# Layer 3 of a four-layer graph network: maxima by a forward and a reversed scan, targets' scores spread before the gather, 476 of 782 columns picked on TensorE in bf16 parts

**Trace summary.** One profiled execution on the slowest core, in us unless ns is written; L12 is line 12 of the kernel. 1 busy time (PEld: TensorE's weight loads), 2 busy tenths in 40 slices (PEclk: granted clock), 3 DMA queues, 4 the chain that ended last, 5 costly groups with the idle time before them and its releaser, 6 DMA issues. The chain is left out here.

```text
span 5708.4 us, 87699 instructions
## 1 busy us (share of the span) xinstructions
PE 3005.9 (53%) x17097; PEld 2503.6 (44%) x17098; DVE 3045.5 (53%) x8831; ACT 1392.8 (24%) x3748; POOL 3772.2 (66%) x4478
## 2 busy tenths in 40 slices
PE   5655445532666666666777752355555553566400
PEld 1444434421555555555667642344444442455300
DVE  6655555567322222225777764566665665677613
ACT  1000000001222221114777732233333333111000
POOL 1677777750477777777888800677777770777653
PEclk6766666666898989988999975555555555676655
DMA  2111111110233333333333302422222221100001
GB/s 58 43 49 50 50 50 50 50 35 6 65 96 93 95 94 95 94 96 81 85 84 85 84 4 25 76 50 50 50 50 50 50 48 5 21 2 2 13 24 34
DMA packets 379480, 305.84 MB, mean 54 GB/s; under 512 B 100340, under 2 KB 337476, under 8 KB 378806
## 3 DMA queue, kind: packets, MB, share of 16 engines
q0 software_dynamic: 97504, 164.55, 11.7%
q1 hardware_dynamic: 277844, 139.69, 10.8%
q10 hardware_dynamic: 4098, 1.25, 0.1%
HBM read 235.55 MB, written 72.90 MB: 54 GB/s over the span
## 5 line engine op out<-in xcount | busy, mean ns | idle before, releaser
L500 POOL DMA_INDIRECT rows<-table,idxs x1250 | 1238.1, 990 | 391.8 <-issue 267.2
L535 POOL DMA_INDIRECT messages<-mrow,pidx x830 | 865.6, 1043 | 331.0 <-issue 235.4
L672 PE MATMUL PS<-rows,onehot 128*128 128x129 f32 x1660 | 340.8, 376 | 495.5 <-DMA rows<-table,idxs 384.1
L672 PEld LDWEIGHTS PS<-rows,onehot 128*128 128x128 f32 x1660 | 300.7, 275 | 521.6 <-issue 514.2
L500 POOL DMA_INDIRECT mrow<-table,idxs x420 | 444.0, 1057 | 116.0 <-issue 90.3
L500 POOL DMA_INDIRECT edge<-table,idxs x400 | 390.7, 977 | 110.9 <-issue 75.1
L1334 DVE TENSOR_TENSOR ACC<-ACC,PS 128x129 f32 x830 | 240.7, 290 | 357.8 <-PE PS L672 240.3
L1472 DVE TENSOR_SCALAR mrow<-pay 128x10 f32 (+1 forms) x166 | 27.3, 165 | 754.2 <-DMA messages<-mrow,pidx 754.2
L751 PE MATMUL PS<-ident,onehot 128*128 128x128 f32 x830 | 219.6, 302 | 386.2 <-DVE onehot L1342 383.7
L1342 DVE TENSOR_TENSOR onehot<-iota,dst_rel 128x640 f32<-128x640 f32 x500 | 410.1, 820 | 15.8 <-PE PS L788 1.5
L812 PE MATMUL PS<-Hn,turned 128*128 x1680 | 232.8, 286 | 164.4 <-ACT turned L1075 162.7
(11 more groups left out here) (417 smaller groups left out, 8370.8 us busy)
## 6 DMA issues: line engine op xcount, KB each, us to landing
edge<-in_edge_attr_dram SPq DMA_DIRECT2D x830, 64.0 KB
rows<-table,idxs POOLq DMA_INDIRECT x1250
rows<-messages SPq DMA_DIRECT2D x280, 66.0 KB
mrow<-messages SPq DMA_DIRECT2D x280, 66.0 KB, 1.9
pay<-messages SPq DMA_DIRECT2D x280, 66.0 KB, 1.9
messages<-mrow,pidx POOLq DMA_INDIRECT x830
mrow<-table,idxs POOLq DMA_INDIRECT x420
edge<-table,idxs POOLq DMA_INDIRECT x400
```

The costliest lines, as they stand in the source:

```text
L500: nc.gpsimd.indirect_dma_start(rings[h // 2][:, j % R, 0:width], None, table[:, :], bass.IndirectOffsetOnAxis(idxs[:, j:j + 1], 0)).then_i ...
L535: nc.gpsimd.indirect_dma_start(messages[:, :], bass.IndirectOffsetOnAxis(pidx[:, j:j + 1], 0), mrow[:, j, :], None, bounds_check=E - 1, oo ...
L672: last = nc.tensor.matmul(seg_ps(h, q), onehot[:, h * H + q, :], rows[:, h * H + q, 0:129], start=True, stop=True)
```

**Starting point.**

- median of 3 runs: 5703.58 us (5701.64 to 5704.63)
- profiled execution, its own time: 5710.23 us
- span of its profile: 5708.4 us
- mean granted TensorE clock: 0.706 of full speed
- busy over the span: GpSimd (POOL): 3772.2 us (66%)
- VectorE (DVE): 3045.5 us (53%)
- TensorE matmul (PE), weight load (PEld): 3005.9 us (53%), 2503.6 us (44%)
- ScalarE (ACT): 1392.8 us (24%)

**Reference program.**

```python
# h = relu(layernorm(x)); weight 128x128 in 4 heads of 32
h = (h @ weight).reshape(N, 4, 32)
row, col = src, dst
x_i, x_j = h[row], h[col]
alpha = einsum('ehc,hc->eh', x_i, att[0, :, :32]) + einsum('ehc,hc->eh', x_j, att[0, :, 32:])
alpha = where(alpha >= 0, alpha, 0.2 * alpha)
amax = segment_max(alpha, col)
e = exp(alpha - amax[col])
s = segment_sum(e, col)
alpha = e / (s[col] + 1e-16)
out = segment_sum(x_j * alpha[:, :, None], col)   # x_j belongs to the target itself
x = x + out.reshape(N, 128)
```

**Modification.**

- The table of scores in DRAM has one row of 8 floats a node, and is written with one contiguous stretch a partition.
- The starts and ends of the segments are computed in layer 1, the continuation flags of the edges in layer 2.
- The target scores of the nodes are scattered to the segments' starts (49 indirect DMAs) while the projection runs and ahead of the gather, and spread along the edges by four scans at the end of the loop; the first segment of a partition takes its start value from one more indirect DMA.
- The fetch runs in 17 iterations: 18 columns by indirect DMA in batches of 6, and 28 columns (5, 5, 5, 4, 5, 4) on TensorE. The one-hots are bf16, and the scores are split into three bf16 parts that three matmuls add up; the picked values lie as head by block, so that the sum over blocks runs over neighbouring elements.
- The maximum of each segment comes to each of its edges on chip, by a forward scan and a reversed scan with a carry in both directions, in place of the way through DRAM and the nodes.
- The sums' scan no longer runs twice: a carry is added where the first segment of a partition goes on. The sums are brought to the nodes in 7 groups of 7 blocks, and each group is scaled, added and stored as it comes.

```diff
 STEPS = -(-TILES // HB)
 SC = -(-E // P)
 SREST = E - (P - 1) * SC
-SG = -(-SC // (2 * R)) * 2 * R
-ITERS3 = SG // (2 * R)
+ITERS3 = 17
+BATCH3 = 6
+MINE3 = (5, 5, 5, 4, 5, 4)
+FETCH3 = 3 * BATCH3
+PICK3 = sum(MINE3)
+FETCHED = ITERS3 * FETCH3
+LAST = 7
 EPS = 1e-5
 IN_RANGE = "a pair's tile is a count cut off at the last tile, and its block the rest of the pair's number"
 
...
-        table3 = nc.dram_tensor("table3", [NB * P, 4], F32, kind="Internal").ap()
+        table3 = nc.dram_tensor("table3", [P * NB, 8], F32, kind="Internal").ap()
         messages = nc.dram_tensor("messages", [E, ROW], F32, kind="Internal").ap()
         score2 = nc.dram_tensor("score2", [NB * P], F32, kind="Internal").ap()
-        seg_max = nc.dram_tensor("seg_max", [P * SC, 4], F32, kind="Internal").ap()
         seg_sum = nc.dram_tensor("seg_sum", [P * SC, 4], F32, kind="Internal").ap()
-        seg_fill = nc.dram_tensor("seg_fill", [P * SC, 8], F32, kind="Internal").ap()
+        seg_fill = nc.dram_tensor("seg_fill", [P * SC, 4], F32, kind="Internal").ap()
 
...
-            sp.wait_ge(s_p3c, 2 * GROUPS)
-            sp.dma_start(table3.rearrange("(b j) f -> j b f", j=P), SN[:, :, 0:4]).then_inc(s_tab[3], 16)
             sp.wait_ge(s_zero, 1)
             sp.dma_start(seg_fill.rearrange("(p i) f -> p i f", i=SC), fill).then_inc(s_fillz, 16)
-            sp.wait_ge(s_scanned, 1)
-            sp.dma_start(seg_max.rearrange("(p i) f -> p i f", i=SC), MX[:, :, :]).then_inc(s_segmax, 16)
+            sp.wait_ge(s_p3c, 2 * GROUPS)
+            sp.dma_start(table3.rearrange("(j b) f -> j b f", b=NB), SN[:, :, :]).then_inc(s_tab[3], 16)
             sp.wait_ge(s_filled, 16 * BLOCKS)
             sp.dma_start(fill, seg_fill.rearrange("(p i) f -> p i f", i=SC)).then_inc(s_fillback, 16)
-            sp.wait_ge(s_scanned, 2)
-            sp.dma_start(seg_sum.rearrange("(p i) f -> p i f", i=SC), MX[:, :, :]).then_inc(s_segsum, 16)
-            sp.wait_ge(s_xnew[3], 1)
-            sp.dma_start(out[0:(BLOCKS - 1) * P, :].rearrange("(b j) f -> j b f", j=P), X[:, 0:BLOCKS - 1, :]
-                         ).then_inc(s_out, 16)
+            sp.wait_ge(s_summed, 1)
+            sp.dma_start(seg_sum.rearrange("(p i) f -> p i f", i=SC), UP[:, :, :]).then_inc(s_segsum, 16)
+            for g in range(LAST):
+                sp.wait_ge(s_xnew[3], g + 1)
+                full = LAST if g < LAST - 1 else LAST - 1
+                at = LAST * g
+                sp.dma_start(out[at * P:(at + full) * P, :].rearrange("(b j) f -> j b f", j=P), X[:, at:at + full, :]
+                             ).then_inc(s_out, 16)
             sp.dma_start(out[(BLOCKS - 1) * P:N, :], X[0:TAIL, BLOCKS - 1, :]).then_inc(s_out, 16)
-            sp.wait_ge(s_out, 32)
+            sp.wait_ge(s_out, 16 * (LAST + 1))
...
-            pool.wait_ge(s_scan, 64)
-            pool.wait_ge(s_tab[3], 16)
-
-            staged()
-            stage(idxs[:, 0:H], scan_idx, 0)
-
-            def scores(i):
-                for h in range(2):
-                    gather(table3, i, h, scan_idx, 3, s_got3, 4, (g4,))
-            repeat(pool, ITERS3, scores, idx_steps)
-
-
-
-            pool.wait_ge(s_segmax, 16)
-            for b in range(BLOCKS):
-                nc.gpsimd.indirect_dma_start(mx_node[:, b, :], None, seg_max[:, :],
-                                             bass.IndirectOffsetOnAxis(end_idx[:, b:b + 1], 0)
-                                             ).then_inc(s_mxnode, 16)
-            pool.wait_ge(s_fill, 1)
             pool.wait_ge(s_fillz, 16)
             for b in range(BLOCKS):
+                if b % 2 == 0:
+                    pool.wait_ge(s_p3c, b // 2 + 1)
                 nc.gpsimd.indirect_dma_start(seg_fill[:, :], bass.IndirectOffsetOnAxis(start_idx[:, b:b + 1], 0),
-                                             fill_node[:, b, :], None, bounds_check=E - 1, oob_is_err=False
+                                             SN[:, b, 4:8], None, bounds_check=E - 1, oob_is_err=False
                                              ).then_inc(s_filled, 16)
+
+            pool.wait_ge(s_tab[3], 16)
+            nc.gpsimd.indirect_dma_start(start_sj, None, table3[:, :], bass.IndirectOffsetOnAxis(start_row, 0)
+                                         ).then_inc(s_startsj, 16)
+            staged()
+
+            def stage3(at, k):
+
+                pool.sem_inc(s_idle, 1)
+                idx_steps(nc.gpsimd.tensor_copy(idxs[:, BATCH3 * k:BATCH3 * k + BATCH3],
+                                                fetch_idx[:, bass.ds(at, BATCH3)]))
+            stage3(0, 0)
+
+            def scores(i):
+                for k in range(3):
+                    if not first(i):
+                        pool.wait_ge(s_row3[k], 16 * BATCH3 * i)
+                        pool.wait_ge(s_got3, 3 * i - 2 + k)
+                        pool.sem_inc(s_idle, 1)
+                    staged()
+                    for j in range(BATCH3 * k, BATCH3 * k + BATCH3):
+                        if j == BATCH3 * k + BATCH3 - 1:
+
+                            if k == 2:
+                                pool.wait_ge(s_row3[0], 16 * BATCH3 * (i + 1))
+                            elif not first(i):
+                                pool.wait_ge(s_row3[k + 1], 16 * BATCH3 * i)
+                            stage3(FETCH3 * i + BATCH3 * k + BATCH3, (k + 1) % 3)
+                        nc.gpsimd.indirect_dma_start(g8[:, j, :], None, table3[:, :],
+                                                     bass.IndirectOffsetOnAxis(idxs[:, j:j + 1], 0)
+                                                     ).then_inc(s_row3[k], 16)
+            repeat(pool, ITERS3, scores, idx_steps)
+
+
             pool.wait_ge(s_segsum, 16)
             for b in range(BLOCKS):
                 nc.gpsimd.indirect_dma_start(sum_node[:, b, :], None, seg_sum[:, :],
                                              bass.IndirectOffsetOnAxis(end_idx[:, b:b + 1], 0)
-                                             ).then_inc(s_sumnode, 16)
+                                             ).then_inc(s_sumnode[b // LAST], 16)
...
+            def turn3(i, u):
+
+                n = V * i + u
+                pe.wait_ge(s_oh3, n + 1)
+                if not (first(i) and u == 0):
+                    pe.wait_ge(s_turned3, n)
+                for q in range(MINE3[u]):
+                    last = nc.tensor.matmul(PS[6 + q // 4][:, q % 4 * P:q % 4 * P + P], onehotb[:, u % 2 * H + q, :],
+                                            identb[:, :], start=True, stop=True)
+                last.then_inc(s_turn3, 1)
+
+            def pick3(i, u):
+
+                n, h = V * i + u, u % 2
+                pe.wait_ge(s_turned3, n + 1)
+                if not (first(i) and u < 2):
+                    pe.wait_ge(s_took3, n - 1)
+                for q in range(MINE3[u]):
+                    for k in range(3):
+                        last = nc.tensor.matmul(spread_ps(h, q), twb[:, h * H + q, :],
+                                                parts[:, k].rearrange("p f b -> p (f b)"), start=(k == 0), stop=(k == 2))
+                last.then_inc(s_sel3, 1)
+
+            def scores(i):
+                for u in range(V):
+                    turn3(i, u)
+                    at = earlier(i, u, 1)
+                    if at:
+                        pick3(*at)
+            pe.wait_ge(s_carry, 2)
+            repeat(pe, ITERS3, scores)
+            pick3(ITERS3 - 1, V - 1)
...
+            step(v.tensor_copy(parts[:, 0], mine))
+            step(v.tensor_tensor(rest, mine, parts[:, 0], ALU.subtract))
+            step(v.tensor_copy(parts[:, 1], rest))
+            step(v.tensor_tensor(rest, rest, parts[:, 1], ALU.subtract))
+            step(v.tensor_copy(parts[:, 2], rest))
...
-            def select(i, h):
-
-                dve.wait_ge(s_sel3, 2 * i + h + 1)
+
+            v.memset(pref01[:, 0:1], 1.0)
+            step(v.tensor_tensor_scan(pref01[:, 1:SC], cont[:, 1:SC], cont[:, 1:SC], 1.0, ALU.mult, ALU.mult))
+            v.memset(sufneg[:, SC - 1:SC], 1.0)
+            step(v.tensor_tensor_scan(sufneg[:, SC - 2::-1], cont[:, SC - 1:0:-1], cont[:, SC - 1:0:-1], 1.0, ALU.mult,
+                                      ALU.mult))
+            v.tensor_scalar(prefneg, pref01, -1.0, 1e38, ALU.add, ALU.mult)
+            step(v.tensor_scalar(sufneg, sufneg, -1.0, 1e38, ALU.add, ALU.mult))
+            one, join = pref01[:, SC - 1:SC], cont[:, 0:1]
+            step(v.tensor_copy(join01, join.to_broadcast([P, 4])))
+            step(v.tensor_scalar(whole01, join01, one, None, ALU.mult))
+            step(v.tensor_tensor(ends4, join01, whole01, ALU.subtract))
+            step(v.tensor_scalar(ends4, ends4, -1.0, 1e38, ALU.add, ALU.mult))
+            step(v.tensor_scalar(join4, join01, -1.0, 1e38, ALU.add, ALU.mult))
+            v.tensor_scalar(whole4, whole01, -1.0, 1e38, ALU.add, ALU.mult).then_inc(s_carry, 1)
+            dve.wait_ge(s_carryp, 1)
```

(219 more changed lines are left out.)

165 lines of the change are left out of this document (81 added, 84 removed).

**After the run.** Faster: a run takes 4.6% less time than it did.

| | before | after |
|---|---|---|
| median | 5703.18 us (5701.64 to 5704.63, 4 runs) | 5438.08 us (5434.04 to 5441.76, 4 runs) |
| ratio to before | | 0.9537, 95% interval 0.9525 to 0.9548 |
| span of the profiled execution | 5708.4 us | 5432.2 us |
| mean granted TensorE clock | 0.706 | 0.719 |

What follows compares the result with a forecast made beforehand. Layer 3 was taken as bound twice: GpSimd's gathers pace the loop, then a serial tail of 330 us follows. Loop's end with last picks and fill scans 5270, tail 145, moved tables 5: 5420 us, range 5380 to 5470.

Steps and rivals of the forecast that it cites:

- The tail: Behind layer 3's loop: maxima and fill no longer go through DRAM, so 145 us instead of 330.
- the carries: In layer 3's tail: the carries of the scans were to take 12 us.
- the twelve corrections by column: In layer 3's tail: twelve corrections by column were to take 16 us.
- The loop: Layer 3's fetch: 306 gathers at 1.28 us are 392 us instead of 518; taken as 400 us with both engines nearly full.
- the 8 us above 392: Layer 3's loop: taken as 400 us, not 392, because VectorE's 22 to 24 us an iteration nearly equal GpSimd's 23.
- VectorE keeps up: Layer 3's loop: 28 picked columns at 0.77 us, 22 to 24 us with handoffs, against GpSimd's 23 us.
- the sum over 52 blocks: Layer 3's loop, on VectorE: the reduction falls from 1990 ns to about 1.25 us, 0.15 us less a column.
- The first step that missed: Ahead of layer 3: tables moved to earlier layers may cost 5 us there.
- The second step that missed: Before layer 3's loop: the scatter (49 issues, about 63 us) hides behind projection and table store; first gather stays near 4856 us.
- the last picks and the fill scans: End of layer 3's loop: with the last picks and four fill scans it was to end at about 5270 us.
- The way to be slower: Layer 3's loop: VectorE sets its length, 1.5 us a picked column, 714 us, total about 5735 us; chance of slower 0.02.

**Why the prediction was right, and where two of its steps missed.**

**The main cause.** The forecast was 5420 us (5380 to 5470), the measured time is 5438 us. The change made the kernel faster by 265 us of 5703 (ratio 0.9537), because it took serial waits out of layer 3's tail (177 us of the span) and indirect DMAs out of its loop (117 us). It lost some of that in layer 2, whose result came 25 us later. The mechanism of the tail and of the loop was forecast; two steps ahead of the loop were not as forecast, and that the sum came so close is in part because errors offset each other.

**The tail: three rounds of 49 indirect DMAs became one behind the loop.** The forecast took the tail from 330 to about 145 us behind a loop that ends with the last picks and scans; counted as the forecast does, from the first addition behind the last picks, it is 138.5 us (5293.7 to 5432.2), and from the last gather to the end 154.6 us where it was 331.8. Inside the 138.5 us two sizes were off: the carries took 5 us for the 12 forecast, and the twelve corrections by column 20 for 16. Each round is store, landing, 49 issues and the landing of the last, with VectorE waiting. With one such round put back between the two scans, its values unused, the tail grew by 67.9 us. The two rounds that left the tail (the maxima to the nodes; the fill to the edges, whose scatter now runs ahead of the loop) are then about 136 of the 177 us; in the trace of the kernel before they take 133.4 us. The grouped end is some 20 more: with one group again, 32.5 us passed behind the last gather instead of 10.3, the gathers of the sums took 3 us less, and the whole tail grew by 20.4 us (by the times alone 16 us). The remaining 21 or so are the fill's load of 10.0 us and the scans; they were read from the two traces and not undone in a run.

**The loop: 306 gathers in place of 400.** The forecast was 1.28 us a gather, so about 392 us, and 400 with VectorE nearly full. It was 399.2 us, 1.30 us each, with VectorE busy 0.91. That the 400 was met is partly luck, as the 8 us above 392 were an allowance for VectorE: GpSimd never waited for VectorE in this loop (its idle time is 77.6 us between issues and 9.0 us behind its own copies of indices), and what filled the 8 us is that a gather took 1.30 us and not 1.28. With 21 columns instead of 18 by DMA and 25 instead of 28 on TensorE the loop took 468.0 us for 357 gathers, although VectorE had more idle time. GpSimd's issue is the unit of cost. The Trainium skill, page "DMA: Bandwidth & Descriptors", section "Anatomy of one DMA — SWDGE (gpsimd) path", puts a fixed 2.0 us on such a DMA, most of it the time until its completion is confirmed. The landing of a gather in this tail, 2.3 us, agrees with that; in a stream of gathers this latency is hidden, and what remains is the 0.95 us that GpSimd is busy and the 0.30 us before the next one.

**VectorE keeps up, with the new layout.** The forecast held that the sum over 52 blocks would fall from 1.99 to 1.25 us for five columns; it fell to 1.24. With the elements of the sum four apart in the tile again, the sum took 1.97 us, the multiplication that fills the tile 0.91 us for 0.59, VectorE was busy 0.96 of the time, and the kernel lost about 110 us, nearly all of what the loop had gained. So the room on VectorE was needed. But the 110 us overstate what the sum's new layout brings: in the kernel before, the multiplication wrote neighbours and took 0.58 us. The sum alone makes up 70 of the 146 us of VectorE's added work, and would have cost some 34 us of time (an estimate with the same 36 us of slack). The Trainium skill, page "SBUF — State Buffer", section "Door 1: The DMA port swizzle", says in its note on 16-byte cachelines that each access that crosses to a new line pays a penalty, and it puts the stride that is free at 4 float32 elements. At exactly this step, 16 bytes, the trace shows a price, 1974 against 1236 ns for the same 1040 elements: it agrees with the first statement and not with the second, and the measurement decides.

**The first step that missed: tables moved to earlier layers "may cost 5 us there".** They made layer 2's result 24.7 us later. The nine operations on the edges' flags are short (6 us), but they stand at the head of layer 2 behind a wait for loads that land late: SyncE issues the first of them at 3578.0 us, behind its own wait for the store of layer 2's scores, two of them then hold its queue for 15.9 and 15.2 us, the last is issued at 3610.9 us, and VectorE goes on at 3623.4. It stood 84 us for them, and the first score of layer 2 came 37.4 us later than before. The step counted the busy time of what was moved and not what it waits for at its new place. With the same operations moved behind layer 2, the ratio fell from 0.9537 to 0.9473, 36 us (in the trace 37 us of the 39.8 by which the span fell; the other 3.1 lie ahead of the edit). Part of this delay was masked, as layer 2's loop itself was 12.7 us shorter than in the kernel before (1115.5 against 1128.2 us): the same 840 gathers kept GpSimd busy 840.1 us instead of 852.0. Why each became shorter stays open.

**The second step that missed: the scatter "hides behind the projection and the store of the table".** It hid only in part. GpSimd issues the 49 DMAs from 4811.4 us, when the first projected nodes are there, to 4876.1 us, 64.7 us for the 63 forecast. But the projection ends at 4858.9 us, and the table's store, issued there, lands in 1.9 us, where it took 23.2 us before. The forecast counted a store as cover that the change itself made short. The first gather came 17.6 us after the table had landed, before 1.2 us, so about 16 us of the scatter stood on the path; in the run with the flags' operations moved it was 18.9 us after the table (4819.5 to 4838.4). The sum does not show it: the shorter store gave back 21.3 us, so from the scaling of layer 2 to the first gather the kernel still became 7.0 us shorter, where the forecast had about 5. These are readings of the traces; no run leaves the scatter out. Nor does a run tell what made the store short: its rows now lie in one contiguous stretch a partition, and the store of the zeroes, which was issued right behind it before (29.7 us to its landing), now goes ahead of it.

**What the 18 us between forecast and result are made of.** The first gather was to come at about 4861 us, the 5 us for the moved tables included; it came at 4878.4, 17 us later, almost all of it layer 2 (24.7 us instead of 5). The loop was 1 us shorter than forecast, the last picks and the fill scans 2 us longer, the tail 6.5 us shorter. The last 6 us are no step of the kernel: the median of the runs (5438.1 us) lies 5.9 us above the span of the profiled execution (5432.2).

**The way to be slower** was that VectorE sets a much longer loop, at 1.5 us a picked column; it was 0.77 us, as forecast (127.79 us busy over 140 us, with 28 columns each 23.5 us, is 0.77).

**What to carry to other kernels.**

Price an indirect gather or scatter by its issues on GpSimd and by what waits for its last landing: where a step waits for a whole round of 49, the round's full 68 us is on the path, and doing the step on chip with a reversed scan and a carry (from the start of the reversed scan to the last correction 24 us here) or running the round under an earlier stage takes it off, as far as that stage lasts: here the projection and the table's store covered all but some 16 us of the scatter, and cover has to be counted again after the change, which had shortened the store. When two engines share a loop, check that both still have room after moving work, and look at the innermost stride of the busier one. And when short work is moved ahead, look at its wait and not at its length: place it where its inputs have landed already and the engine is idle.

**What the runs showed of the hardware that was not expected.**

- Writing with a stride of 16 bytes slows a multiplication as reading slows a sum: 905 ns against 585 for 416 float32 elements with the same inputs.
- A scan along 782 elements takes 1.79 to 1.86 us in either direction and the two-step operation on the same strided columns 1.62 us; the correction passes by column are therefore hardly cheaper than the scans whose second run they replaced.
- The one-hots written in bf16 took as long as those in float32, 821 ns against 816 for 640 elements; a gain can be seen on TensorE alone: the products with the scores kept it busy 254.0 us for 400 columns of edges before and 181.2 us for 476 after, with three matmuls a column after. The granted clock was also higher in the steady windows (0.80 against 0.68 of full speed), so the type is not the only difference.
